# Merging cut sums with maxima kept on chip, x of the first node tiles loaded early, and the second FFN product in plain f32

## What was changed

The maxima stay in SBUF, in the tensor `lanes`, which now outlives the edge loop: the stores to `cut_max` and the loads from it are gone. In the merge, TensorE brings heads to 8 partitions by 16 products with columns of the identity, and ScalarE writes them out in step order. VectorE runs the maximum scan and the four factors ahead of its work on the joined rows. TensorE spreads a third of the keep factors before it transposes the factors. GpSimd takes a first power in the merge. x of the first four node tiles is loaded at the end of the merge's SyncE queue, and GpSimd adds the two vectors to x of the first three tiles there, ahead of the scatter. W2 is loaded once in f32; the split of gelu on ScalarE and VectorE is gone, and `down` is one plain f32 product.

```diff
-            sp.wait_ge(kept_copied, 1)
-            for n, rows in enumerate((score, prob)):
-                sp.dma_start(dram["cut_max"][n, :].rearrange("(b l) -> b l", l=L), rows[0:BLOCKS, :]).then_inc(max_stored, 16)
-            sp.wait_ge(max_stored, 32)
...
-            pe.wait_ge(max_kept, BLOCKS)
-            for n in range(2):
-                last = nc.tensor.transpose(turn_ps[0:BLOCKS, n * L:(n + 1) * L], kept[:, n, :], ident[0:L, 0:L])
-            last.then_inc(kept_turned, 1)
...
-            act.wait_ge(kept_turned, 1)
-            act.wait_ge(x_ready, 2 * BLOCKS + 6)
-            nc.scalar.activation(score[0:BLOCKS, :], turn_ps[0:BLOCKS, 0:L], ACT.Copy)
-            nc.scalar.activation(prob[0:BLOCKS, :], turn_ps[0:BLOCKS, L:2 * L], ACT.Copy)
-            act.drain().then_inc(kept_copied, 1)
...
-WEIGHTS = {"Wp": (DIM, DIM), "W2": (FFN, DIM)}
+WEIGHTS = {"Wp": (DIM, DIM)}
...
-        maxes = sb("maxes", [P, 2, CT, H], f32)
+        kept = sbuf["lanes"][:].rearrange("p s c -> p (s c)")[0:BLK * H, 1700:1700 + 2 * BLOCKS].rearrange("p (n b) -> p n b", n=2)
...
+            nc.gpsimd.memset(power[:], -0.5).then_inc(power_set, 1)
+            pool.wait_ge(power_set, 1)
+            nc.gpsimd.tensor_tensor(power_try[:], ident[:, 0:1], power[:], ALU.pow).then_inc(power_set, 1)
...
+            for t in range(3):
+                pool.wait_ge(sbuf["x_loaded"][t], 16)
+                for n, (dst, v) in enumerate((("x_bp", "bp"), ("x_b", "ln2_b"))):
+                    nc.gpsimd.tensor_tensor(sbuf[dst][:, t], sbuf["x_in"][:, t], sbuf[v][0:NT], ALU.add).then_inc(sbuf["x_sums"], 1)
...
-            for n in range(2):
-                sp.dma_start(maxes[:, n, 0:CT - 1, :], dram["cut_max"][n, 0:full * H]
-                             .rearrange("(c p h) -> p c h", p=P, h=H)).then_inc(max_in, 16)
-            sp.wait_ge(consts, 3)
-            for n in range(2):
-                sp.dma_start(maxes[0:rows[-1], n, CT - 1, :], dram["cut_max"][n, full * H:]
-                             .rearrange("(p h) -> p h", h=H)).then_inc(max_in, 16)
             for n, f in enumerate((0, 2)):
                 sp.dma_start(flag_row[:, n], dram["flag"][f:f + 1, :].to_broadcast([H, TAB])).then_inc(flag_in, 16)
+            sp.wait_ge(consts, 2)
             for n, buf in enumerate((first, last)):
                 sp.dma_start(buf[:, 0:CT - 1, :], dram["cut"][n, 0:full, :].rearrange("(c p) f -> p c f", p=P)).then_inc(cut_in, 16)
                 sp.dma_start(buf[0:rows[-1], CT - 1, :], dram["cut"][n, full:STEPS, :]).then_inc(cut_in, 16)
...
                 sp.dma_start(t_rows[p0:p1], t_acc[p0:p1, :, :]).then_inc(stored, 16)
...
             sp.dma_start(sbuf["W1"][:], dram["W1"].rearrange("(c p) n -> p c n", p=P)).then_inc(w_in, 16)
+            sp.dma_start(sbuf["W2"][:], dram["W2"].rearrange("(c p) n -> p c n", p=P)).then_inc(w_in, 16)
...
+            for t in range(4):
+                sp.dma_start(sbuf["x_in"][:, t], dram["x"][t * NT:(t + 1) * NT, :]).then_inc(sbuf["x_loaded"][t], 16)
...
-            pe.wait_ge(consts, 13)
-            pe.wait_ge(max_in, 16 * 4)
-
-            for n in range(2):
-                if n == 1:
-                    pe.wait_ge(max_sb, 1)
-                for c in range(CT):
-                    ins = nc.tensor.transpose(small_ps[0:H, c // 4, (c % 4) * P:(c % 4 + 1) * P], maxes[:, n, c, :], ident[:])
+            pe.wait_ge(consts, 12)
+            for n, place in ((1, small_ps), (0, wide_ps[0])):
+                for j in range(BLK):
+                    ins = nc.tensor.matmul(place[0:H, j // 4, (j % 4) * BLOCKS:(j % 4 + 1) * BLOCKS],
+                                           ident[0:BLK * H, j * H:(j + 1) * H], kept[:, n, :], start=True, stop=True)
                 ins.then_inc(turned, 1)
...
+            def spread_keep(g):
+                f0, fn = CHK[g]
+                for half, s0, s1 in halves():
+                    ins = nc.tensor.matmul(wide_ps[g][0:fn, half, 0:s1 - s0], sel[:, f0:f0 + fn], fac[:, 1, s0:s1],
+                                           start=True, stop=True)
+                ins.then_inc(keep_ps, 1)
+
+            pe.wait_ge(max_sb, 2)
+            pe.wait_ge(fac_made, 2)
+            spread_keep(0)
             pe.wait_ge(fac_made, 4)
-            pe.wait_ge(max_sb, 2)
             for n in range(4):
                 for c in range(CT):
                     ins = nc.tensor.transpose(small_ps[:, 0, (n * CT + c) * H:(n * CT + c + 1) * H],
                                               fac[:, n, c * P:(c + 1) * P], ident[0:H, 0:H])
             ins.then_inc(fac_turned, 1)
-
-            for g, (f0, fn) in enumerate(CHK):
-                for half, s0, s1 in halves():
-                    ins = nc.tensor.matmul(wide_ps[g][0:fn, half, 0:s1 - s0], sel[:, f0:f0 + fn], fac[:, 1, s0:s1],
-                                           start=True, stop=True)
-                ins.then_inc(keep_ps, 1)
+            for g in (1, 2):
+                spread_keep(g)
 
             pe.wait_ge(u_ready, 1)
             for g, (f0, fn) in enumerate(CHK):
...
+            for n, (buf, place) in enumerate(((m_last, small_ps), (m_first, wide_ps[0]))):
                 act.wait_ge(turned, n + 1)
-                nc.scalar.activation(buf[:, 0:4 * P], small_ps[0:H, 0, :], ACT.Copy)
-                nc.scalar.activation(buf[:, 4 * P:TAB], small_ps[0:H, 1, 0:TAB - 4 * P], ACT.Copy)
+                for half in range(2):
+                    nc.scalar.activation(buf[:, S].rearrange("h (b j) -> h j b", j=BLK)[:, 4 * half:4 * half + 4, :],
+                                         place[0:H, half, 0:4 * BLOCKS].rearrange("h (j b) -> h j b", j=4), ACT.Copy)
...
             step(V.tensor_scalar(hold_w[:], hold_w[:], BIG, -BIG, ALU.mult, ALU.add))
             step(V.tensor_scalar(hold_c[:], flag_row[:, 0], BIG, -BIG, ALU.mult, ALU.add))
+            dve.wait_ge(max_sb, 2)
+            step(V.tensor_tensor_scan(m_open[:, 1:STEPS + 1], hold_w[:, S], m_last[:, S], -BIG, ALU.add, ALU.max))
+            before = m_open[:, 0:STEPS]
+            V.tensor_tensor(fac[:, 0, S], m_last[:, S], m_open[:, 1:STEPS + 1], ALU.subtract).then_inc(fac_dve, 1)
+            step(V.tensor_tensor(fac[:, 1, S], before, hold_w[:, S], ALU.add))
+            V.tensor_tensor(fac[:, 1, S], fac[:, 1, S], m_open[:, 1:STEPS + 1], ALU.subtract).then_inc(fac_dve, 1)
+            step(V.tensor_tensor(hold_c[:, S], hold_c[:, S], before, ALU.add))
+            step(V.tensor_tensor(m_all[:, S], hold_c[:, S], m_first[:, S], ALU.max))
+            V.tensor_tensor(fac[:, 2, S], m_first[:, S], m_all[:, S], ALU.subtract).then_inc(fac_dve, 1)
+            V.tensor_tensor(fac[:, 3, S], hold_c[:, S], m_all[:, S], ALU.subtract).then_inc(fac_dve, 1)
             step(V.tensor_tensor(whole[:], flag_col[:, 0], flag_col[:, 2], ALU.mult))
...
-                sp.dma_start(x_in[:, t], dram["x"][t * NT:(t + 1) * NT, :]).then_inc(x_loaded[t], 16)
...
-            add_x(0, 0, 0)
             root(0, 1)
-            add_x(1, 1, 0)
             add_h1(0, 0)
             root(0, 2)
-            add_x(2, 2, 0)
             add_h1(1, 1)
...
+                    pe.wait_ge(act_done, 2 * t + half + 1)
...
-                    pe.wait_ge(act_done, 2 * t + half + 1)
-                    for a, w in ((act_hi, w2_hi), (act_hi, w2_lo), (act_lo, w2_hi)):
-                        if a is act_lo:
-                            pe.wait_ge(act_low, 2 * t + half + 1)
-                        for f in range(4 * half, 4 * half + 4):
-                            ins = nc.tensor.matmul(down_ps[n], a[:, f, :], w[:, f, :],
-                                                   start=(a is act_hi and w is w2_hi and f == 0),
-                                                   stop=(a is act_lo and f == FC - 1))
+                    pe.wait_ge(act_done, 2 * t + half + 1 + 2)
+                    for f in range(4 * half, 4 * half + 4):
+                        ins = nc.tensor.matmul(down_ps[n], act_t[:, f, :], w2[:, f, :], start=(f == 0), stop=(f == FC - 1))
...
                         f = 4 * half + m
                         ins = nc.scalar.activation(act_t[:, f, :], up_ps[half][:, m, 0:NT], ACT.Gelu, bias=b1[:, f:f + 1])
-                    ins.then_inc(gelu_done, 1)
-                    act.wait_ge(gelu_done, 2 * t + half + 1 + 2)
-                    nc.scalar.activation(act_hi[:, 4 * half:4 * half + 4, :], act_t[:, 4 * half:4 * half + 4, :],
-                                         ACT.Copy).then_inc(act_done, 1)
-
-            act.sem_inc(gelu_done, 2)
+                    ins.then_inc(act_done, 1)
+
+            act.sem_inc(act_done, 2)
...
-            def low_act(t, half):
-                dve.wait_ge(act_done, 2 * t + half + 1)
-                fs = slice(4 * half, 4 * half + 4)
-                V.tensor_tensor(act_lo[:, fs, :], act_t[:, fs, :], act_hi[:, fs, :], ALU.subtract).then_inc(act_low, 1)
...
```

(80 more changed lines are left out.)

3 lines of the change are left out of this document (removed).

## What the kernel has to compute

```
score = einsum('ehd,ehd->eh', K[src], Q[dst]) / sqrt(HD) + edge_bias
ex = exp(score - segment_max(score, dst)[dst])
out = segment_sum(ex / segment_sum(ex, dst)[dst] * V[src], dst)
h1 = layer_norm(x + out @ Wp + bp, ln1_g, ln1_b)
y = layer_norm(h1 + gelu(h1 @ W1 + b1) @ W2 + b2, ln2_g, ln2_b)
result = layernorm(x + y)
```

## Baseline

| what | before |
|---|---|
| median of 3 runs | 1920.34 us (1919.92 to 1924.74) |
| profiled execution: time, span | 1921.11 us, 1919.4 us |
| TensorE busy, VectorE busy | 1699.0 us (89%), 1674.4 us (87%) |
| ScalarE busy, GpSimd busy | 964.7 us (50%), 1167.1 us (61%) |
| one f32 instruction of the edge loop's sums (L783, 128x264) | mean 412 ns |
| one L1511 instruction (`down`, high part of W2, low part of gelu) | mean 303 ns |
| one L1595 instruction (low part of gelu) | mean 887 ns |
| 1600 to 1800: TensorE, VectorE, ScalarE busy | 199.42, 171.23, 114.45 us; granted clock 1.00 |
| 1430 to 1450: TensorE, VectorE busy | 9.63, 13.28 us; granted clock 0.50; DMA share 0.95 |
| 1450 to 1470: TensorE, VectorE busy | 12.88, 12.11 us; granted clock 0.59; DMA share 0.10 |

### One profiled run, no edit

How to read it: one execution, slowest core, us unless ns; L and a number is a source line. 1 busy time by engine, 2 the same in 40 slices (tenths; PEclk the granted TensorE clock), 3 DMA queues, 4 the chain that set the end, 5 groups by cost and what they waited for, 6 DMA issues and landing times. The chain is left out here.

```text
span 1919.4 us, 47668 instructions
## 1 busy us (share of the span) xinstructions
PE 1699.0 (89%) x10610; PEld 1245.4 (65%) x10610; DVE 1674.4 (87%) x3245; ACT 964.7 (50%) x2351; POOL 1167.1 (61%) x1253
## 2 busy tenths in 40 slices
PE   7968999898999899898998899898825999999997
PEld 5865555555555555555555555565513999999997
DVE  5578999999999999999999999999964788888886
ACT  5554445555555545555455545555431556555554
POOL 3157667776776776776776776776422455555554
PEclk9988999999999999999999999999965999999999
DMA  8727667777777777777777777777573111111110
GB/s 276 234 66 208 186 189 192 194 195 194 192 194 194 195 191 194 194 195 194 192 194 193 194 192 194 193 193 195 142 205 86 35 47 49 43 46 49 45 44 25
DMA packets 145167, 299.07 MB, mean 156 GB/s; under 512 B 39713, under 2 KB 77326, under 8 KB 145133
## 3 DMA queue, kind: packets, MB, share of 16 engines
q0 software_dynamic: 71920, 238.95, 45.3%
q1 hardware_dynamic: 70789, 57.92, 10.2%
q10 hardware_dynamic: 2424, 1.79, 0.3%
HBM read 266.96 MB, written 31.62 MB: 156 GB/s over the span
## 5 line engine op out<-in xcount | busy, mean ns | idle before, releaser
L609 POOL DMA_INDIRECT b_kv<-d_kv,b_idx x880 | 882.2, 1003 | 367.5 <-issue 253.8
L783 PE MATMUL b_o_ps<-b_xw,b_sum_w 128*128 128x264 f32 x1760 | 543.0, 412 | 123.0 <-DVE b_xw L969 61.5
L783 PEld LDWEIGHTS b_o_ps<-b_xw,b_sum_w 128*128 128x128 f32 x1760 | 281.5, 189 | 286.7 <-ACT b_lanes L877 237.3
L877 ACT ACTIVATE b_lanes<-b_o_ps 32x264 f32<-32x264 f32 x880 | 291.4, 376 | 271.6 <-DVE t_acc L980 263.5
L980 DVE TENSOR_TENSOR t_acc<-t_acc,b_o_ps 128x264 f32 x880 | 370.4, 421 | 59.2 <-DVE t_acc L980 26.0
L727 PE MATMUL b_q_ps<-q_parts,b_pick_t 128*128 x2640 | 350.8, 277 | 2.5 <-DVE b_prod L932 2.4
L932 DVE TENSOR_TENSOR b_prod<-b_kv,b_q_ps 128x512 f32<-128x512 f32 x440 | 286.4, 672 | 13.2 <-DMA b_kv<-d_kv,b_idx 9.1
L727 PEld LDWEIGHTS b_q_ps<-q_parts,b_pick_t 128*128 128x128 bf16 x2640 | 243.0, 99 | 68.9 <-issue 4.0
L941 DVE TENSOR_REDUCE b_score<-b_prod 128x32 f32<-128x1024 f32 x220 | 268.4, 1220 | 10.6 <-PE b_turn_ps L770 1.3
L969 DVE TENSOR_TENSOR b_xw<-b_kv,b_prob 128x1056 f32<-128x1056 f32 x220 | 275.0, 1250 | 0.0
L848 ACT ACTIVATE b_pick_t<-b_hot_ps,b_one 128x512 bf16<-128x512 f32 x220 | 151.2, 687 | 109.4 <-PE b_hot_ps L747 106.8
(11 more groups left out here) (217 smaller groups left out, 2164.7 us busy)
## 6 DMA issues: line engine op xcount, KB each, us to landing
b_kv<-d_kv,b_idx POOLq DMA_INDIRECT x880
d_kv<-a_kvst SPq DMA_DIRECT2D x48, 260.0 KB, 4.4
n_t_in<-d_t SPq DMA_DIRECT2D x50, 128.9 KB
n_x_in<-in_x SPq DMA_DIRECT2D x50, 125.0 KB
out<-n_res SPq DMA_DIRECT2D x50, 125.0 KB
d_t<-t_acc SPq DMA_DIRECT2D x1, 5775.0 KB
a_raw<-in_xT SPq DMA_DIRECT2D x9, 640.0 KB, 6.3
b_lanes<-d_nq SPq DMA_DIRECT2D x111, 32.2 KB
```

Of the source, the lines that this page charges most:

```text
L609: nc.gpsimd.indirect_dma_start(out=kv[:, q * BLK + j, :], out_offset=None, in_=dram["kv"], in_offset=bass.IndirectOffsetOnAxis(ap=idx[:, q ...
L783: nc.tensor.matmul(o_ps[j % 4][:, 0:XC], sum_w[:, j * P:(j + 1) * P], xw[:, j, :], start=True, stop=True).then_inc(sum_made, 1)
L877: nc.scalar.activation(lanes[96:P, j, :], o_ps[j % 4][96:P, 0:XC], ACT.Copy).then_inc(cut_copied, 1)
```

## Expected

It took TensorE, hardly waiting, to bound the node loop, and a chain over single engines the merge. Sum: 1920.3 - 10 (merge) - 1 (first tiles) + 6 (f32 products) - 0.5 (last tile), about 1915; predicted 1914.5 us, range 1907 to 1921.5.

## Measured

The edit saved 0.88% of the run time.

The changed kernel took 1902.8 us (median of 4 runs, 1901.21 to 1908.79) against 1920.13 us for the kernel before: ratio 0.9912, 95% interval 0.9897 to 0.9927.

The account below looks back on a forecast made before the run.

Parts of the forecast that it names:

- What VectorE and ScalarE lose there was beside the path: Node loop, down products: removing gelu's split from VectorE and ScalarE gains nothing, as TensorE hardly waits; no size given.
- The waits seen on TensorE: Node loop, down products before the change: about 0.5 us of the 3.38 us a tile was waiting for gelu's split.
- The price of an f32 instruction: Node loop, down products: 0.22 us at 256 columns, 3.57 us a tile; entered as 6 us more over 50 tiles.
- The sign of what the forecast compared: Node loop, down products: 16 plain f32 instructions take longer than 24 one-pass ones with waits, 0.1 to 0.15 us a tile.
- 10 us, and 1 us at the first tiles: Merge 10 us shorter after some give-back; node loop start 1 us shorter, x loads no longer between the t loads.
- given back: Merge: GpSimd's x sums before the scatter and late x cost part of the 11.5 us gain, leaving 10 us.

## Looking back

### Why the prediction was wrong

**The main cause.** The kernel is 17.3 us faster because a tile of the node loop takes 8.27 us instead of 8.42 us and its first tiles start with less waiting (9.5 us in the node loop together), and because the merge is 7.9 us shorter. In the node loop the decisive part is what the change takes off VectorE: the two subtracting passes a tile that make gelu's low part, 1.8 us. With ScalarE's and VectorE's share of the split put back into the changed kernel, and their result read by no product, the tile went back to 8.41 us and the kernel took 1910.92 us; with ScalarE's share put back alone the tile stayed at 8.27 us. The traces show the way: beside these passes two sums on GpSimd took 1.00 and 1.17 us a tile, without them 0.72 and 0.73 us, and the sums stand in GpSimd's queue ahead of a root that VectorE waits for in every tile.

**"What VectorE and ScalarE lose there was beside the path" was the step that failed.** The forecast took TensorE for the limit of the node loop, since it hardly waited (busy for 199.42 of 200 us), and priced the change by TensorE's instructions alone. The limit was a loop through VectorE and GpSimd. VectorE took 4.88 us from the result of one tile (`res`) to the first norm of a later one (`h`), without a wait for a product; from there GpSimd ran three sums and the root without a pause, and the next `res` started 3.55 us after `h`. Together this is the tile of 8.42 us. The root's input was ready 0.49 us before the root started, so in that stretch the sums set the pace, and VectorE's passes counted by holding them up. After the change the stretch took 2.82 us, VectorE waited for TensorE's products, and TensorE set the tile. What the passes would cost without holding GpSimd wasn't tried.

The waits seen on TensorE, which the forecast put at 0.5 us a tile, were waits for gelu's low part, which came out of this loop. With 24 float32r instructions and no split the tile took 7.71 us, so at least 0.71 us of 8.42 us was slack of TensorE that its busy share hid. The Trainium skill (Trainium Kernel Development and Optimization, section Performance Expectations) calls matmul busy time a bad metric for how close a kernel is to its roofline, and the share of peak arithmetic (MFU) and the busy share of weight loads good ones. The traces agree here: the busy time of products was 199.42 us before and 200.00 us without the split, that of weight loads 186.02 us and 198.28 us. After the change they don't: weight loads were busy for 186.43 us although TensorE's instructions followed each other without a gap, since the f32 instructions of 256 columns start 0.209 us apart and their loads last 0.188 us.

**The price of an f32 instruction was too high.** The forecast took 0.22 us at 256 columns from a run of eight instructions of the edge loop, and so 3.57 us a tile against 3.38 us before. That is 0.19 us a tile and 9.5 us over 50 tiles; the forecast entered 0.1 to 0.15 us and 6 us, and gives no reason for the smaller figure. The sixteen took 3.35 us, 0.209 us each. With this price the term would have been 1.5 us less instead of 6 us more, 7.5 us of the 14 us between a node loop forecast 4.5 us longer, its first tiles included, and one measured 9.5 us shorter. Most of the rest is time that TensorE lost before in the other part of the tile: 5.04 us of 8.42 us before, 4.92 us of 8.27 us after. The forecast took off one mean instruction (0.412 us) and divided by the seven intervals left, so a fault of a tenth of a microsecond in that end, which is modelled by the profile, is 0.014 us on each; sixteen in a row without a gap leave no such doubt. What widened the edge loop's interval wasn't tried. The sign of what the forecast compared was right: a tile takes 0.55 us more with the f32 product than with three float32r products that wait for no split (8.266 against 7.712 us). It paid all the same since the loop through VectorE and GpSimd had held the old ones to 8.42 us.

**The merge came out near the forecast, by two errors that offset each other.** The forecast was 10 us, and 1 us at the first tiles; measured are 7.9 us, and 2.7 us at the first tiles when the second product was left as it was. That the sum came near is luck. The scan over the maxima started 9.1 us earlier after the end of the edge loop (12.91 instead of 21.97 us), as forecast. The transposes of the joined rows came 15.3 us earlier, not 11.5, since the scan also shrank from 6.16 to 1.98 us: with W2's split gone, GpSimd's pass over W2 no longer ran beside it (with the plain product alone in the old kernel it took 1.98 us at its old place). Then 8.1 us were given back, which the forecast named but put at 1.5: the scatter's distance from the end of the edge loop fell by 7.2 us only (60.25 to 53.10 us), because six sums of x stood ahead of it in GpSimd's queue and x came last. With the sums moved behind the scatter the merge took 62.77 us instead of 68.69 us, and the kernel 1897.74 us.

**The parts don't add up in the merge.** With the plain product alone in the old kernel the merge gained 6.5 us; with everything but the plain product it gained 9.0 us; with both it gained 7.9 us, and between 7.9 and 8.8 us in three profiles that share the changed merge. With both, the first total was ready 44.07 us after the end of the edge loop, but the first sum of x started only at 48.56 us; with everything but the plain product these were 48.61 and 46.92 us. So what the missing pass over W2 saves ahead of the first total is lost again while the scatter waits for x.

### What to carry to other kernels

Before work is called beside the path, follow the chain round one turn of the loop: from an engine's operation to the same one of the next turn, and, where the engine waits for another, through that engine's queue. If the chain closes without a wait for the busiest engine, it can set the pace, however idle its engines look. Ask also what the work holds up on other engines while it runs. Work taken off the slowest chain is then worth only what lies between its pace and that of the next, here 0.15 us (8.42 to 8.27 us) of the 1.8 us a tile that VectorE lost. And when work is put ahead of a queue's critical issue because it "has time there", compare when its data land with when the issue could start.

### What the runs showed of the hardware

In the merge of the kernel before, a pass of GpSimd over two SBUF operands held a VectorE scan of two SBUF operands: the pass ran until 1430.16 (1423.83 + 6.33), the scan was issued at 1425.84 and ended at 1432.00, 1.84 us after the pass, and it took 1.98 us in all where no pass ran beside it. The Trainium skill (SBUF — State Buffer, section SBUF: two separate sides) says that the two engines share a pair of ports as an exclusive lock for a whole instruction; the trace agrees in that the scan waited for the end of the pass rather than running at half speed. It holds the other way round too: in the changed kernel with the old second product put back, GpSimd's pass over Wp, issued during the scan, took 2.36 us, and 1.26 us in the old kernel with the plain product alone, where nothing ran on VectorE beside it. The same shows in small in the node loop before, in both directions: the second of VectorE's two low passes of a tile, issued during GpSimd's first sum of x, took 1.15 and 1.23 us in two tiles, and the first 0.67 us; GpSimd's sum into `h_b`, issued during the first low pass, took 1.00 us, and its second sum of x, issued during the second, 1.17 us, where each took 0.72 to 0.73 us in the changed kernel without the passes.
